# Graph attention layer: which pairs' negative weights ScalarE makes in a turn, five instead of three

## The edit

The tuple of pairs whose negative weights ScalarE makes in turns 1 to 9 goes from pairs 5, 9 and 13 to pairs 2, 6, 10, 14 and 17. VectorE leaves these pairs out; the order of all else is as it was.

```diff
-NEG_ACT = (5,9,13)
+NEG_ACT = (2, 6, 10, 14, 17)
```

## The program it belongs to

```python
h = jnp.maximum(_layernorm(x, axis=-1), 0.0)
Wh = h @ W
f1 = Wh @ a1
f2 = Wh @ a2
e = jax.nn.leaky_relu(f1 + f2.T, negative_slope=0.2)
att = jax.nn.softmax(jnp.where(adj > 0, e, -9e15), axis=-1)
x = x + jax.nn.relu(att @ Wh)
```

## Where the time went without the edit

| | |
|---|---|
| time, median of 3 runs | 764.85 us (764.13 to 766.06) |
| the profiled execution | 767.05 us, span 765.0 us |
| TensorE matmul busy | 660.3 us (86%) |
| VectorE busy | 622.5 us (81%) |
| ScalarE busy | 560.5 us (73%) |
| 440 to 720 us, granted TensorE clock | 1.00 |
| 560 to 600 us, busy of 40 us | TensorE 39.14, VectorE 37.74, ScalarE 33.05 |
| L978, `mneg` on VectorE, 173 times | 410 ns each |
| L664 and L667, `mneg` on ScalarE, 27 times | 1035 and 1128 ns each |
| L671, `mpos` on ScalarE, 200 times | 1037 ns each |
| matmuls L527 waiting for L681, 420 to 755 us | 7.7 us in 9 waits, the longest 0.9 |

### Its profile

One profiled execution on the slowest core, in us unless ns is written; L12 is line 12 of the kernel. 1 busy time (PEld: TensorE's weight loads), 2 busy tenths in 40 slices (PEclk: granted clock), 3 DMA queues, 4 the chain that ended last, 5 costly groups with the idle time before them and its releaser, 6 DMA issues.

```text
span 765.0 us, 17705 instructions
## 1 busy us (share of the span) xinstructions
PE 660.3 (86%) x6527; PEld 574.8 (75%) x6527; DVE 622.5 (81%) x1339; ACT 560.5 (73%) x738; POOL 124.3 (16%) x167
## 2 busy tenths in 40 slices
PE   0385899999999999992577999999999999999992
PEld 0274789889889889881456788888888888888882
DVE  7584676777766767766799999999999999999982
ACT  1285577777777777673687989797979797988882
POOL 3543332332233323100221000000000000000000
PEclk9999899999999999995799999999999999999997
DMA  9799999999999999702001230303041000000000
GB/s 183 71 95 143 153 143 156 210 162 163 207 115 114 115 97 102 71 2 55 15 1 61 89 132 16 148 0 147 0 159 43 13 0 13 2 13 5 8 11 16
DMA packets 52790, 62.15 MB, mean 81 GB/s; under 512 B 10839, under 2 KB 51337, under 8 KB 51462
## 3 DMA queue, kind: packets, MB, share of 16 engines
q0 software_dynamic: 27920, 25.10, 36.3%
q1 hardware_dynamic: 23856, 35.99, 13.8%
q10 hardware_dynamic: 966, 0.42, 0.2%
HBM read 121.14 MB, written 15.41 MB: 178 GB/s over the span
## 4 chain that ended last, share of the span: by engine, by line
PE 72%; DVE 11%; issue 5%; ACT 5%; DMA 4%; POOL 2%; DVEq 0%; ACTq 0%; POOLq 0%
PE ps L527 41%; PE ps L453 19%; PE ps L438 10%; DVE arena L965 4%; ACT mask L612 2%; DMA class_code<-mask 2%; DVE arena L796 2%; DVE arena L926 1%; PE ps L470 1%; DMA arena<-in_L_gnn_h_dram 1%; DVE stage L814 1%; ACT arena L681 1%; PE ps L463 1%; ACT arena L575 1%; DVE xs L830 1%
## 5 line engine op out<-in xcount | busy, mean ns | idle before, releaser
L527 PE MATMUL ps<-arena 128*128 128x258 f16 x3200 | 362.3, 274 | 27.2 <-DVE arena L978 10.8
L527 PEld LDWEIGHTS ps<-arena 128*128 128x128 bf16 x3200 | 309.4, 97 | 80.1 <-issue 14.8
L965 DVE SCALAR_TENSOR_TENSOR arena<-arena,mask 128x500 bf16<-128x500 f32 x400 | 282.2, 746 | 0.2
L612 ACT ACTIVATE mask<-ps 128x1000 fp8e5<-128x1000 f32 x200 | 199.5, 1002 | 78.1 <-PE ps L438 78.0
L453 PE MATMUL ps<-arena 128*128 128x257 f16 x1600 | 213.5, 276 | 20.1 <-DVE stage L814 12.2
L671 ACT ACTIVATE arena<-arena 128x1000 bf16<-128x1000 bf16 x200 | 198.6, 1037 | 35.2 <-PE ps L527 18.0
L926 DVE TENSOR_SCALAR arena<-mask 128x1000 bf16 (+1 forms) x200 | 144.2, 721 | 81.4 <-ACT mask L612 76.8
L453 PEld LDWEIGHTS ps<-arena 128*128 128x128 bf16 x1600 | 148.0, 98 | 44.3 <-DVE stage L814 14.7
L438 PE MATMUL ps<-arena 128*128 128x125 bf16 x1600 | 126.0, 221 | 16.1 <-DMA arena<-class_code 15.8
L438 PEld LDWEIGHTS ps<-arena 128*128 128x128 fp8e5 x1600 | 108.6, 99 | 22.8 <-issue 15.9
L327 POOL DMA_DIRECT2D arena<-in_adj_dram x100 | 77.3, 777 | 137.8 <-PE ps L438 133.8
(11 more groups left out here) (115 smaller groups left out, 261.7 us busy)
## 6 DMA issues: line engine op xcount, KB each, us to landing
arena<-in_adj_dram POOLq DMA_DIRECT2D x50, 437.5 KB, 12.5
mask_spill<-mask SPq DMA_DIRECT2D x5, 2500.0 KB, 12.8
mask<-mask_spill SPq DMA_DIRECT2D x5, 2500.0 KB, 9.0
xs<-in_x_dram SPq DMA_DIRECT2D x10, 256.0 KB, 7.1
arena<-in_L_gnn_h_dram SPq DMA_DIRECT2D x10, 256.0 KB, 10.0
arena<-in_adj_dram POOLq DMA_DIRECT2D x50, 50.8 KB, 13.6
arena<-f_row SPq DMA_DIRECT2D x10, 248.0 KB, 6.2
out_dram<-xs SPq DMA_DIRECT2D x10, 248.0 KB
```

The source lines that it names most:

```text
L527: last = nc.tensor.matmul(acc_b[:, t, m, :], src[:, p % 4, j, t * ST:t * ST + P], xm[:, k, m].rearrange("p h c -> p (h c)"), start=(k == 0 ...
L612: nc.scalar.activation(mask[:, dsn(g % HALF, 1), 2 * s:2 * s + 2, :].rearrange("p s k c -> p (s k) c"), sets[set_of("pair", s, first)][:, ...
L965: last = nc.vector.scalar_tensor_tensor(vbuf[:, p % 4, j, :], f1b[:, dsn(q % HALF * GW, GW)], nf2[:, k:k + 1], m, ALU.is_gt, ALU.add)
```

## Expected

TensorE was taken to set the pace from turn 1 on, with VectorE nearly as busy but not waited for from turn 2. Sum: 764.85 + 5.9 - 0.4, about 770.3 us; range 766.8 to 773.0.

## Timing with the edit

New time over old: 1.0089, so slower.

The kernel with five pairs takes 771.43 us (median of 4 runs, 771.11 to 772.0) against 764.91 us before (median of 4 runs, 764.13 to 766.06): ratio 1.0089, 95% interval 1.0071 to 1.0106. It is 6.5 us slower.

A forecast was written before the change was run, and what follows sets the result against it.

The forecast's parts named there:

- the place of one couple: Right after ScalarE's evacuation: pair 2's couple starts its positive weights 2.23 us later, so TensorE runs out of ready pairs.
- VectorE's relief: Two threshold instructions per turn, 0.41 us each, leave VectorE; claimed worth nothing in turns 2 to 9.
- the amount: Two more Abs and Relu couples per turn on ScalarE, 2.23 us each; claimed that ScalarE has slack for them.
- the 4.5 us of the forecast: Work added to ScalarE per turn by two more couples of 2.23 us each.
- the other four pairs: Pairs 6, 10, 14 and 17 in each turn: claimed back from ScalarE with more than a microsecond in hand.
- The size of the wait: TensorE before pair 2's matmuls: claimed to stand about 0.65 us once per turn, 5.9 us over nine turns.
- The step that failed: turn 1: Turn 1 lasts 0.87 us more because VectorE is behind; relief may return part, so 0.4 us taken off.

## Review

### Why the forecast of a slower kernel came true, and where its sum was off

**The main cause is the place of one couple.** Layer 2 goes over 20 pairs of source blocks in each of ten turns; a couple is the Abs and the Relu with which ScalarE, in place of VectorE, makes the negative weights of a pair ahead of its positive ones. ScalarE works in order. In each of turns 1 to 9 it evacuates the accumulators and then makes the masks of pair 2; meanwhile TensorE has only pairs 0 and 1 ready, 3.57 us of work. With Abs and Relu of the negative weights ahead of it, the positive Relu of pair 2 ended 0.64 us after pairs 0 and 1 were used up, and the matmuls began 0.05 us later: a wait of 0.69 us, once per turn, at the head of a chain with no slack. The turn went from 36.59 to 37.29 us. Moving the first couple from pair 2 to pair 3, with five pairs still on ScalarE, brought the time back to 765.08 us against 764.82; putting pair 2 in place of pair 5 among the three of before cost the whole loss, 771.37 us (one of its four runs 768.03); giving couples to both pairs 2 and 3 cost 18.4 us.

**That VectorE's relief is worth nothing in turns 2 to 9: right.** In turn 3 VectorE was busy 34.52 us instead of 35.35 and TensorE's matmuls took no less. With five pairs on ScalarE in places that delayed no matmul of these turns (3, 6, 10, 14 and 17) the kernel took 1.0006 of the time before. VectorE's new waits, 11.4 us for the buffer that the late pair holds, held up no matmul: the 288 matmuls behind the gap run without another.

**That ScalarE can carry the amount: right.** With the first couple at pair 3, ScalarE was busy 34.89 us in turn 3, which took 36.63 us against 36.59 before. Its busy time rose by 3.7 us from 31.18, less than the 4.5 us of the forecast. The forecast that the other four pairs, 6, 10, 14 and 17, come back with more than a microsecond in hand held for three of them. In the trace after, pair 6 was ready at 504.45 + 1.04 = 505.49 us and wanted at 499.60 + 4 x 1.787 = 506.75; pairs 10 and 14 had 1.25 and 1.81 us in hand, but pair 17 only 0.96 us, which was still enough.

**The size of the wait: 0.65 forecast, 0.69 to 0.71 measured.** The couple took 2.27 us (496.24 to 498.51), not the 2.23 read in mid-turn, since its Abs took 1.08 us right behind the evacuation. The prices of ScalarE's instructions were taken from the rows. The Trainium skill, page "ScalarE: Activation LUTs", section "What ACT_TABLE_LOAD costs", gives an ACTIVATE with immediate operands 186 ns and 0.833 ns per element, about 93 ns more for an operand read per partition, and about 93 ns of overlap for neighbours. By that, an estimate for 1000 elements is 1019 ns for the Abs and 1112 for the Relu with its bias; the page after has 1037 and 1128, and four Relus without waits between them took 3.81 us, 0.92 us apart, so the trace agrees within 2%.

**The step that failed: turn 1.** The forecast read turn 1's 36.60 us, 0.87 more than the others, as VectorE's backlog, and took 0.4 us off because the change relieves VectorE. VectorE is behind at the end of turn 0, but what it costs turn 1 is lost in pair 0, before any couple, so the relief comes too late: TensorE's weight loads in the timeline of before stop three times for the evacuation. The first three lines are TensorE's last matmuls of turn 0, ScalarE's positive weights of pair 1 of the new turn and its first evacuation.

```profile
415.31 5.49 PE L527 MATMUL ps<-arena 128*128 128x258 f16 x48 [0.83 <-DVE arena L978]
419.84 1.04 ACT L671 ACTIVATE arena<-arena 128x1000 bf16<-128x1000 bf16 x1 [0.25 <-DVE arena L965]
420.78 0.46 ACT L681 ACTIVATE stage<-ps,arena 128x258 f32<-128x258 f32 x1
...
421.66 0.34 PEld L527 LDWEIGHTS ps<-arena 128*128 128x128 bf16 x4 [1.14 <-ACT arena L681]
422.39 0.34 PEld L527 LDWEIGHTS ps<-arena 128*128 128x128 bf16 x4 [0.40 <-ACT arena L681]
423.13 0.34 PEld L527 LDWEIGHTS ps<-arena 128*128 128x128 bf16 x4 [0.40 <-ACT arena L681]
423.86 2.23 PEld L527 LDWEIGHTS ps<-arena 128*128 128x128 bf16 x21 [0.40 <-ACT arena L681]
```

At the end of turn 0 ScalarE still waits for VectorE's comparison of pair 1 and comes to the evacuation only at 420.78 us, when all four tiles are already done (415.31 + 5.49 = 420.80, the last matmul being drawn 0.17 long), so TensorE follows it tile by tile. In turn 3 it comes in time to wait 1.35 us for TensorE instead. This is read from the traces; no run changed it. After the change these 0.87 us are still there (4.59 us for the first 32 matmuls instead of 3.73), and ScalarE was later than in other turns: it began the evacuation 0.88 us ahead of TensorE's new turn (418.76 against 419.64), in turn 3 1.99 us ahead (493.35 against 495.34). It made pair 2 late by 0.94 us: 425.00 less (419.64 + 4.59 - 0.17), the 0.17 being the end of the last matmul. Turn 1 went from 37.47 to 38.42 us, 0.95 longer, where the forecast had 0.65 less 0.4. So the sum of the turns is 8 x 0.71 + 0.95 = 6.6 us, measured 6.5 us; the forecast said 5.5 us, and 771.43 us against 770.3 lies within its range. About 0.7 of the 1.1 us between is turn 1, the rest the 0.05 us per turn.

### What to carry to other kernels

An in-order engine with slack in the turn can still be late at one point of it: before moving work to it, set for each item the time at which it is ready against the time at which it is wanted, above all right behind a block of other work, where the lead is smallest. Here five pairs on ScalarE cost 0.9% or nothing, and the place of one of them decided which. Taking load off VectorE, for which no matmul of turns 2 to 9 waited, gave nothing back, though it was busy 35.35 of 36.59 us.

### What the runs showed of the hardware

ScalarE's 1000-element pass was a little longer directly behind the evacuation, whichever it was: 1.08 us for the Abs with the change and 1.08 us for the Relu where pair 2 had no couple, against 1.02 to 1.04 us in mid-turn. The passes that followed that first one without a wait were longer too, as the Abs of pair 3 with 1.08 us at 568.00 us in the kernel with pair 3. The runs do not show why. Dependent instructions of ScalarE started further apart than independent ones: Abs to Relu 1.05 to 1.11 us, while Relus in a row started 0.92 us apart with 1.02 to 1.04 us each.
